# Mixer tail: Newton steps written as products of columns, norm applications and scaling of x on ScalarE, GpSimd adding the activation first

## What was changed

- `layer_norm_stats` gets a second form for the twenty norms of the tail: t = r * r and t = t * nw1 as two tensor_tensor products in place of one scalar_tensor_tensor with a column as its scalar, and one further column, -mean * rstd. Such a norm has 15 counted steps, not 11.
- The two applications of a norm (L1314, L1368) and the scaling of x (L743) become ScalarE activations (Identity with scale and bias columns). The copy of the two scale columns (L741) is gone.
- On ScalarE the order of a turn is: scale x, gelu, round the hidden part, apply a's norm for t + 1, copy the turned xf of t - 1, round a's high part of t + 1, apply the second norm of t.
- GpSimd adds a to `rest` first and then the biases; VectorE reads the router logits behind the second norm, and writes z0 only once ScalarE has read it.

```diff
-        LN_STEPS = 11
+        LN_STEPS, LN_TAIL = 11, 15
         PASSES = [("Q", Wq, bq), ("K", Wk, bk), ("FK", Wfk, bfk), ("FQ", Wfq, bfq), ("V", Wv, bv)]
...
         TANHS = ("FK", "FQ")
-        LN0 = T
         HT = T // 2
...
             e.sem_inc(wait_passed, 1)
+        def ln_of(t, n):
+            if n == 0:
+                return LN_STEPS * T + LN_TAIL * (0 if isinstance(t, int) and t == 0 else 2 * t - 1)
+            return LN_STEPS * T + LN_TAIL * (2 * T - 1 if is_last(t, T) else 2 * t + 2)
...
                 r = TAIL if is_last(t, T) else P
-                if isinstance(t, int):
-                    pool.wait_ge(x_loaded[u], 16 * (t // 2 + 1))
-                else:
-                    wait_alone(pool, x_loaded[u], 8 * t + (16 - 8 * u))
-                nc.gpsimd.tensor_copy(xs2[:, :], x_scale[:, ds(2 * t, 2)]).then_inc(xs_ready, 1)
                 wait_alone(pool, xs_ready, t + 1)
-                nc.gpsimd.tensor_scalar(rest[0:r, u, :], rest[0:r, u, :], xs2[0:r, 0:1], xs2[0:r, 1:2], ALU.mult,
-                                        ALU.add).then_inc(rest_step, 1)
-                pool.wait_ge(rest_step, 2 * t + 1)
-                nc.gpsimd.tensor_tensor(rest[0:r, u, :], rest[0:r, u, :], bsum[0:r], ALU.add).then_inc(rest_step, 1)
-                pool.wait_ge(rest_step, 2 * t + 2)
                 pool.wait_ge(a_ready, t + 1)
-                nc.gpsimd.tensor_tensor(rest[0:r, u, :], rest[0:r, u, :], at[0:r], ALU.add).then_inc(rest_ready, 1)
-            pool.wait_ge(x_scaled, 1)
+                nc.gpsimd.tensor_tensor(rest[0:r, u, :], rest[0:r, u, :], at[0:r], ALU.add).then_inc(rest_step, 1)
+                pool.wait_ge(rest_step, t + 1)
+                nc.gpsimd.tensor_tensor(rest[0:r, u, :], rest[0:r, u, :], bsum[0:r], ALU.add).then_inc(rest_ready, 1)
             pool.wait_ge(row_loaded, 16 * NROW)
...
-            def layer_norm_stats(z, l):
+            def layer_norm_stats(z, n, steps=LN_STEPS):
...
                 last.then_inc(ln_step, 1)
-                n = LN_STEPS * l
                 wait_alone(dve, ln_step, n + 1)
...
                     to = rstd[:, :] if k == 2 else nw[:, 5 + 2 * k:6 + 2 * k]
-                    dve.wait_ge(ln_step, n + 5 + 2 * k)
-                    dve.scalar_tensor_tensor(t, r, nw[:, 1:2], r, ALU.mult, ALU.mult).then_inc(ln_step, 1)
-                    dve.wait_ge(ln_step, n + 6 + 2 * k)
+                    if steps == LN_STEPS:
+                        dve.wait_ge(ln_step, n + 5 + 2 * k)
+                        dve.scalar_tensor_tensor(t, r, nw[:, 1:2], r, ALU.mult, ALU.mult).then_inc(ln_step, 1)
+                        dve.wait_ge(ln_step, n + 6 + 2 * k)
+                    else:
+                        dve.wait_ge(ln_step, n + 5 + 3 * k)
+                        dve.tensor_tensor(t, r, r, ALU.mult).then_inc(ln_step, 1)
+                        dve.wait_ge(ln_step, n + 6 + 3 * k)
+                        dve.tensor_tensor(t, t, nw[:, 1:2], ALU.mult).then_inc(ln_step, 1)
+                        dve.wait_ge(ln_step, n + 7 + 3 * k)
                     dve.scalar_tensor_tensor(to, t, 1.5, r, ALU.add, ALU.mult).then_inc(ln_step, 1)
-                dve.wait_ge(ln_step, n + LN_STEPS)
+                if steps == LN_STEPS:
+                    dve.wait_ge(ln_step, n + LN_STEPS)
+                else:
+                    dve.wait_ge(ln_step, n + steps - 1)
+                    dve.scalar_tensor_tensor(nw[:, 9:10], mv[:, 0:1], -1.0, rstd[:, 0:1], ALU.mult, ALU.mult).then_inc(
+                        ln_step, 1)
...
                 dve.wait_ge(raw_loaded[u], 16 * (t // 2 + 1))
-                layer_norm_stats(raw[:, u, :], t)
+                layer_norm_stats(raw[:, u, :], LN_STEPS * t)
                 dve.tensor_copy(xstat[:, 2 * t:2 * t + 1], mv[:, 0:1])
...
                     dve.wait_ge(x2_stored, 16 * t - 16)
+                    dve.wait_ge(xf_ready, t - 1)
                 for region, j0, nj in att_regions:
...
                     between()
-                layer_norm_stats(z0, ln_of(t, 0))
+                layer_norm_stats(z0, ln_of(t, 0), LN_TAIL)
                 if isinstance(t, int) and t == 0:
                     dve.wait_ge(ba_b1_loaded, 32)
-                unless_first(dve, t, s2_ready, t)
-                unless_first(dve, t, rest_ready, t)
-                dve.tensor_scalar(at, z0, mv[:, 0:1], rstd[:, 0:1], ALU.subtract, ALU.mult).then_inc(a_norm, 1)
                 dve.wait_ge(a_norm, t + 1)
...
                 dve.tensor_tensor(at, at, bias[:, 1, :], ALU.add).then_inc(a_ready, 1)
-            def ln_of(t, n):
-                if n == 0:
-                    return LN0 if isinstance(t, int) and t == 0 else 2 * t + (LN0 - 1)
-                return (LN0 + 2 * T - 1) if is_last(t, T) else 2 * t + (LN0 + 2)
...
                     dve.wait_ge(x2_stored, 16 * T - 16)
+                    dve.wait_ge(xf_ready, T - 1)
                 dve.tensor_tensor(z0, acc[1][:, :], rest[:, u, :], ALU.add).then_inc(x2_ready, 1)
+                dve.wait_ge(x2_ready, t + 1)
+                layer_norm_stats(z0, ln_of(t, 1), LN_TAIL)
                 if not (isinstance(t, int) and t == 0):
                     read_logits(t - 1)
-                dve.wait_ge(x2_ready, t + 1)
-                layer_norm_stats(z0, ln_of(t, 1))
-                unless_first(dve, t, s6_ready, t)
-                unless_first(dve, t, xf_stored, 16 * t)
-                dve.tensor_scalar(xf, z0, mv[:, 0:1], rstd[:, 0:1], ALU.subtract, ALU.mult).then_inc(xf_ready, 1)
...
+            def scale_x(t, u):
+                r = TAIL if is_last(t, T) else P
+                if isinstance(t, int):
+                    act.wait_ge(x_loaded[u], 16 * (t // 2 + 1))
+                else:
+                    wait_alone(act, x_loaded[u], 8 * t + (16 - 8 * u))
+                act.activation(rest[0:r, u, :], rest[0:r, u, :], ACT.Identity, bias=x_scale[0:r, ds(2 * t + 1, 1)],
+                               scale=x_scale[0:r, ds(2 * t, 1)]).then_inc(xs_ready, 1)
+            def apply_a(t):
+                wait_alone(act, ln_step, ln_of(t, 0) + LN_TAIL)
+                unless_first(act, t, s2_ready, t)
+                unless_first(act, t, rest_ready, t)
+                act.activation(at, z0, ACT.Identity, bias=nw[:, 9:10], scale=rstd[:, 0:1]).then_inc(a_norm, 1)
+            def apply_xf(t):
+                wait_alone(act, ln_step, ln_of(t, 1) + LN_TAIL)
+                unless_first(act, t, s6_ready, t)
+                unless_first(act, t, xf_stored, 16 * t)
+                act.activation(xf, z0, ACT.Identity, bias=nw[:, 9:10], scale=rstd[:, 0:1]).then_inc(xf_ready, 1)
             def fin_step(t, u):
+                scale_x(t, u)
                 act.wait_ge(z1_ready, t + 1)
...
                 act.copy(hh_all[:, :], mB[:, :]).then_inc(g_hi, 1)
+                if not is_last(t, T):
+                    apply_a(t + 1)
                 if not (isinstance(t, int) and t == 0):
...
                     a_high(t + 1)
+                apply_xf(t)
...
             act.wait_ge(side_stored, 16 * (KD + T))
+            act.wait_ge(x_scaled, 1)
+            apply_a(0)
             a_high(0)
```

## The program it belongs to

```python
out = num / den                                   # attention, per head
a = _ln(out.reshape(B, L, d), ga, ba)             # (out - mean) / sqrt(var + 1e-5) * ga + ba
h = a + (gelu(a @ W1 + b1, approximate=False) @ W2 + b2)
mixer = h + xn                                    # xn = layernorm(x)
...
x = x + gnn(xn) + mixer                           # gnn ends in hout @ wdec.T + bdec
x = x + ffn(_layernorm(x))                        # router logits are taken from _layernorm(x)
```

## Where the time went without the edit

| what | value |
|---|---|
| median of 3 runs (lowest, highest) | 1532.58 us (1529.76, 1532.64) |
| profiled execution: its time, its span | 1528.06 us, 1526.5 us |
| PE, DVE, ACT, POOL busy, share of the span | 88%, 59%, 38%, 33% |
| mean granted TensorE clock | 0.933 |
| L850 (first half of a Newton step), all 90 | 54.3 us busy, mean 603 ns |
| L850, the 56 between 960 and 1215 us | shortest 219 ns, median 220 ns, longest 2399 ns |
| L852 (second half of it), same stretch | median 159 ns |
| L1314 and L1368 (norm applied, 128x1024, DVE) | 0.81 us each |
| 128x1024 copy from the transposed tile on ACT (L1846, L1830) | 1.02 and 1.01 us |
| DVE gap between the end of "a" and its first transposed reader's split, turn at 1045 us | 5.68 us |

### Profiler output for the unedited kernel

How to read it: one execution, slowest core, us unless ns; L and a number is a source line. 1 busy time by engine, 2 the same in 40 slices (tenths; PEclk the granted TensorE clock), 3 DMA queues, 4 the chain that set the end, 5 groups by cost and what they waited for, 6 DMA issues and landing times.

```text
span 1526.5 us, 18840 instructions
## 1 busy us (share of the span) xinstructions
PE 1339.5 (88%) x6831; PEld 1136.0 (74%) x6831; DVE 894.6 (59%) x1734; ACT 585.6 (38%) x877; POOL 505.5 (33%) x375
## 2 busy tenths in 40 slices
PE   3699999999999999999899973588989854999996
PEld 3588777778888888888678862477777654898995
DVE  4466478766666435645144544577676746666762
ACT  2233255555655545545243431011111120555562
POOL 0000165645654656665233310233232400112111
PEclk9799999999999999999999995699999965899999
DMA  4443467777777666876365334223232122678894
GB/s 157 135 151 148 137 212 197 190 233 219 231 216 235 177 191 183 265 200 160 92 207 165 114 105 116 69 76 107 65 112 73 72 80 97 214 223 252 262 253 79
DMA packets 85115, 246.93 MB, mean 162 GB/s; under 512 B 16294, under 2 KB 31432, under 8 KB 85034
## 3 DMA queue, kind: packets, MB, share of 16 engines
q1 hardware_dynamic: 46736, 139.86, 27.8%
q0 software_dynamic: 20624, 69.53, 19.1%
q10 hardware_dynamic: 17674, 36.48, 6.4%
HBM read 181.90 MB, written 63.93 MB: 161 GB/s over the span
## 4 chain that ended last, share of the span: by engine, by line
PE 65%; DVE 14%; issue 9%; DMA 7%; ACT 4%; POOL 1%; ACTq 0%; POOLq 0%; DVEq 0%; SPq 0%
PE acc L2163 8%; PE acc L2164 8%; PE acc L2166 8%; DVE nw L850 3%; PE acc L2342 2%; PE acc L2343 2%; PE acc L2344 2%; PE mB L2057 2%; PE mB L2058 2%; DMA kv_sb<-in_L_gnn_wenc_dram 1%; PE tp L2044 1%; PE acc L2265 1%; PE acc L2266 1%; PE acc L2267 1%; DMA kv_sb<-in_L_gnn_lin_weight_dram 1%
## 5 line engine op out<-in xcount | busy, mean ns | idle before, releaser
L2163 PE MATMUL acc<-W,xh_all 128*128 128x512 f32 x800 | 320.6, 401 | 1.1 <-POOL xl_all L662 1.1
L2164 PE MATMUL acc<-W,xh_all 128*128 128x512 f32 x800 | 313.2, 392 | 0.0
L2166 PE MATMUL acc<-W,xl_all 128*128 128x512 f32 x800 | 247.9, 391 | 0.0
L673 POOL DMA_INDIRECT W<-h_d,edge_cols x170 | 168.7, 992 | 173.7 <-PE mB L2058 130.5
L662 POOL TENSOR_TENSOR xl_all<-raw,xh_all 128x1024 fp32r<-128x1024 f32 x50 | 120.2, 2404 | 301.3 <-ACT xh_all L1670 295.4
L1005 DVE SCALAR_TENSOR_TENSOR W<-W,edge_cols 128x500 fp32r<-128x500 f32 x170 | 114.4, 736 | 115.9 <-ACT W L1737 115.7
L2163 PEld LDWEIGHTS acc<-W,xh_all 128*128 128x128 f32 x800 | 151.2, 189 | 32.0 <-POOL xl_all L662 1.6
L2166 PEld LDWEIGHTS acc<-W,xl_all 128*128 128x128 f32 x800 | 150.7, 188 | 32.4
L2164 PEld LDWEIGHTS acc<-W,xh_all 128*128 128x128 f32 x800 | 151.4, 189 | 29.8 <-issue 0.5
L1737 ACT ACTIVATE W<-W,edge_cols 128x500 fp32r<-128x500 f32 x170 | 106.5, 703 | 107.3 <-PE mB L2058 102.9
L920 DVE TENSOR_TENSOR W<-wraw,W 128x1024 fp32r<-128x1024 f32 x48 | 77.0, 1616 | 45.7 <-ACT W L1633 45.6
(11 more groups left out here) (401 smaller groups left out, 3043.2 us busy)
## 6 DMA issues: line engine op xcount, KB each, us to landing
wraw<-in_L_ffn_w_dram SPq DMA_DIRECT2D x32, 512.0 KB
raw<-xT_d SPq DMA_DIRECT2D x30, 512.0 KB, 3.6
za<-in_L_ffn_w_dram SPq DMA_DIRECT2D x16, 512.0 KB
zn<-in_L_ffn_w_dram SPq DMA_DIRECT2D x16, 512.0 KB
xT_d<-ot ACTq DMA_DIRECT2D x10, 512.0 KB, 2.6
qT_d<-ot ACTq DMA_DIRECT2D x10, 512.0 KB, 5.1
kT_d<-ot ACTq DMA_DIRECT2D x10, 512.0 KB, 4.7
raw<-kT_d SPq DMA_DIRECT2D x10, 512.0 KB, 4.5
```

The source lines that it names most:

```text
L673: nc.gpsimd.indirect_dma_start(rows_at(v, k).bitcast(F32), None, h2_d[:, :], bass.IndirectOffsetOnAxis(ap=src_t[:, c:c + 1].bitcast(U32), ...
L2163: pe.matmul(to, xh[u][:, xk], slot_hi(s, 512 * h, 512 * h + 512), start=k == 0, stop=False)
L2164: pe.matmul(to, xh[u][:, xk], slot_lo(s, 512 * h, 512 * h + 512), start=False, stop=False)
L2166: last = pe.matmul(to, xl[u][:, xk], slot_hi(s, 512 * h, 512 * h + 512), start=False, stop=k == KD - 1)
```

## Timing with the edit

The edit saved 1.6% of the run time.

The kernel after takes 1506.88 us in the median of 4 runs (1505.57 to 1507.45), the kernel before on the same chip 1532.07 us (1529.76 to 1532.64). The ratio is 0.9837 with a 95% interval of 0.982 to 0.9854: 25 us less.

A forecast was written before the change was run, and what follows sets the result against it. The prediction took TensorE to set the tail's pace, waiting for a gelu made late by VectorE's held second norm. Its sum was 1532.6 - 19 (gap) - 4 (clock) + 2 (longer norms) = 1511.5 us, range 1502 to 1523.

The forecast's parts named there:

- The path: Tail: TensorE sets the pace; nearly all its idle time is one wait for the gelu, 20.0 us in 8 turns.
- the hold-up: Second norm on VectorE: two one-element columns take 1.81 and 2.22 us beside GpSimd's additions, not 0.22; 3.6 us a turn.
- twice over: Second norm: plain products replace the long operands, and GpSimd is idle while it runs; norm ends near 1032.3, not 1035.1 us.
- The gap: TensorE before the gelu's transposes: 0.4 us instead of 2.48; nine turns have that wait, 19 us gained.
- ScalarE's two operations ahead of the gelu: ScalarE applies the second norm and scales x before the gelu, 1.0 us each, giving back part of the gain.
- The clock: Tail stretch with the gap: granted clock 0.92, not 1.00; with the gap nearly closed 0.4 us more a turn, 4 us.
- The longer norms: Each tail norm gets four more small operations (0.7 us) and a trip to ScalarE (0.4 us); 2 us charged.
- the serial ends: Tile 0 and the last tile, where the longer norm is on the path: 2 us lost.
- the chain that gives a: Other turns: a is ready some 3 us before it is transposed, so 1.6 us more stays hidden, barely.

## Afterwards

### Why the prediction was right in its time, and wrong in one of its two causes

**The path: right.** The prediction said that TensorE sets the pace of the tail and loses 2.5 us a turn to a late gelu, because VectorE's second norm is held up by GpSimd's additions. The kernel took 1506.9 us where 1511.5 was forecast (the terms written down add up to 1511.6), in the range of 1502 to 1523. The wait for gelu fell from 24.2 to 5.5 us in nine turns.

**What takes the hold-up away: half wrong.** The prediction said "twice over": by the Newton steps written as products of columns, and by GpSimd's work moving behind the norm. Only the second is true, and it is the main cause of the measured outcome. In the kernel before, with nothing changed but that GpSimd's work on `rest` waits for the second norm, the time fell from 1530.9 to 1495.8 us, by 35 us. With the products alone it rose from 1529.2 to 1541.8 us: a product of two columns took 1.80 us beside GpSimd's addition, where the longer form had taken 1.81. And the kernel after with the products taken out again took 1495.8 us, 33 us under its own before. The error was to read two held rows of one line as a property of that operation. The line after it ran in 0.16 us because it began in the 0.1 us between GpSimd's two additions; with the additions moved by 1.7 us against the norm it was the one that took 2.36 us. The longest of that line in the tail of the kernel before, 968 ns, was a sign of it. That the time came out in spite of this error was luck: of the two ways that the prediction held to be enough, the one that works was also in the change.

**What is held.** Beside a GpSimd addition, VectorE's column operations with two tensors in SBUF were held, whatever their form (1.80, 1.81, 2.22, 2.36 us for 0.16 to 0.22), each until the addition ended. The same Newton steps with one tensor operand took 0.21 to 0.28 us beside the same additions, and with that alone the kernel before went from 1530.9 to 1503.5 us. The Trainium skill says in SBUF — State Buffer, section "Who interferes with whom", that a VectorE instruction with two SBUF inputs contends with a GpSimd instruction that reads SBUF. The traces agree, with the numbers just given. The same section of the Trainium skill says that `tensor_scalar` can enter the modes that use both ports, with its one input, and that the engine which issues first then has the shared ports for its whole instruction while the other is blocked. The traces agree: the norm's application, a `tensor_scalar` of 128x1024, took 3.00 instead of 0.81 us, or in the turns between, where it went at its usual speed, GpSimd's addition took 2.85 instead of 2.37 us; which of the two came first is inferred from the durations. The columns of the same operation, one element long, were not held in the rows read here. For a column operation with two tensors these rows show only the one order, VectorE held and GpSimd not.

**The gap: right.** A gap of TensorE before the transposes of the gelu of 0.4 us was forecast in place of 2.48, with 19 us gained in nine turns. It was 0.37 us in seven of them (0.79 in the first, 2.15 in the last), and 18.7 us were gained. ScalarE's two operations ahead of the gelu were taken as 1.0 us and are 1.24 and 1.23 us.

**The clock: the mechanism right, the size too small.** 4 us were forecast, from a mean clock of 0.92 in one stretch. The nine turns gained 25.1 us, so 6.4 us are left beside the 18.7 us of waiting. The turns show why: before, they took 24.9 or 26.6 us, since the clock fell behind the gap in four of eight (granted 0.57 to 0.68 over the next 3.5 us, 1.00 in the other four); after, 22.9 us each at 1.00. The prediction took 0.4 us a turn from that mean without a sum; 8% of the stretch of 22 us is 1.8 us, which is near the 1.6 to 1.7 us that each of the four long turns lost. In the last turn the clock fell in both kernels (0.57 behind a gap of 4.21 us, 0.59 to 0.65 behind one of 2.15 us).

**The longer norms: the size too large.** The prediction charged 2 us to the serial ends. Measured were 0.7 us more behind the last turn and 0.6 us less ahead of the first one. There the norm of tile 0 had been held as well (2.40 us for one column in the kernel before, 0.16 us after), which the prediction had not looked at. From the kernel before:

```profile
967.08 0.97 DVE L852 SCALAR_TENSOR_TENSOR nw<-nw 128x1 f32<-128x1 f32 x1
968.08 2.40 DVE L850 SCALAR_TENSOR_TENSOR nw<-nw 128x1 f32<-128x1 f32 x1
```

The first of these two columns was held beside GpSimd's scaling of x, which began at 966.82 and ended at 968.04 us; the second beside the addition that followed. So it need not be an addition that holds a column. In the turns between, the prediction put the chain that gives a at 1.6 us more, though its own terms (0.7 and 0.4 us) make 1.1. Measured from the norm's statistics to the finished a, it grew from 7.1 to 8.2 us. It stayed hidden, with 0.4 us to spare in the turn at 1045 us, but for tile 1, where TensorE waited 0.8 us for it.

**What was missed.** The parts were priced as one, and as harmless where they are hidden. The products cost about 8 us by the ratios to the kernel before (0.9837 with them, 0.9782 without; the intervals do not touch), 6.8 us by the tail's stretch in the traces. Of that, an estimated 1.6 us is the clock: the last turn gained 2.0 us without them where the others gained 0.4, and the clock fell in it only with them. The norm applications and the scaling given to ScalarE bought nothing measurable once GpSimd's additions were out of the way: the change without the products has a ratio of 0.9782, the kernel before with only GpSimd's work made to wait 0.9775. Its use in the kernel after is that GpSimd's additions wait for the scaling, which stands behind the second norm in ScalarE's order; a plain wait does the same. When the scaling was moved ahead of the norm's application, with the products kept, the time went up to 1518.1 us. Why the clock fell in some turns and not in others stays open: gaps of the same 2.48 us stood before both, and the length of the gap was not varied by itself.

### What to carry to other kernels

When a tiny VectorE operation takes microseconds, look at what GpSimd runs at that moment and where the two end together, before rewriting the operation. Then either move GpSimd's large operation to a time when VectorE reads one tensor or PSUM (one wait gave 35 us here), or write the small steps with one tensor operand and column scalars (27 us). The larger part of the division of the attention output, which reads one tensor from PSUM and one from SBUF, took 1.02 us beside an addition in the kernel after and 1.02 us without one in the kernel before. Test each part of such a change by itself: here one part carried all of the gain and another took back 8 us.

### What the runs showed of the hardware that was not expected

- Which of the two engines goes ahead is settled within tenths of a microsecond. With the Newton steps written with one tensor operand, the norm's application came in successive turns at the change from one GpSimd addition to the next: once it took 3.00 us, once 0.81 us, and then the addition took 2.85 instead of 2.37 us. The records are not fine enough to say which came first. This made turns of two lengths.
- In the kernel before, gaps of TensorE of 2.48 us stood before a fallen clock twice (0.62 and 0.57 over 3.5 us) and before one that stayed at 1.00 twice; of three gaps of 2.38 us it fell behind two. The first gap of the tail, 2.92 us, left it at 1.00. With the products alone the gaps were 2.9 to 3.0 us, it fell in seven of eight turns (0.53 to 0.66), and such a turn took 27.1 us; the first gap, 3.40 us, again left it at 1.00. With gaps of 0.37 us, and with one of 1.76 us, it did not fall.
- In the kernel before, a column operation of VectorE was also held beside GpSimd's scaling of x, which reads one tensor, and not beside its additions alone: one element per partition took 0.97 us, until the scaling ended.
